# Masking by matmul moved to earlier tiles, and a new order of turns, values and maxima, in a fused attention kernel

## What was changed

The list of walls has 14 tiles in place of 15 and lies earlier: tiles 1, 3, 4, 6 and 7 now get walls, tiles 8, 11, 15, 18, 22, 24, 28 and 30 lose theirs, tiles 23 and 29 are new as well, and 9, 10, 12, 14, 17, 20 and 26 keep theirs. The wall matmul leaves the score and is issued by itself, at the end of the step that follows its score, with its own semaphore (walled) for the exponential. ScalarE takes the exponentials of tiles 1 and 2 later. In step 15 the values come before the score of tile 20, the turns of groups 3 to 7 come at the end of steps 3, 7, 12, 15 and 19 in place of inside steps 4, 8, 12, 16 and 20, and VectorE reads the second maximum in step 15 in place of 14. The diff, cut to its core:

```diff
-WALL_TILES = (8, 9, 10, 11, 12, 14, 15, 17, 18, 20, 22, 24, 26, 28, 30)
+WALL_TILES = (1, 3, 4, 6, 7, 9, 10, 12, 14, 17, 20, 23, 26, 29)
 WALL = 2.0 ** 36
...
 BOUND_STEP = 13
+TURN_STEPS = {3: 3, 7: 4, 12: 5, 15: 6, 19: 7}
...
         scores_ready, exp_ready, masked = sem("scores_ready"), sem("exp_ready"), sem("masked")
-        wall_ready, absent_done = sem("wall_ready"), sem("absent_done")
+        wall_ready, absent_done, walled = sem("wall_ready"), sem("absent_done"), sem("walled")
         hi_ready, lo_ready, summed, sums_ready = (sem("hi_ready"), sem("lo_ready"), sem("summed"),
...
             to_unit(1)
+            absences(1)
             scale(0)
+            absences(3)
             y_scales(3)
             to_unit(2)
+            absences(4)
             y_scales(4)
             to_unit(3)
-            absences(8)
+            absences(6)
+            absences(7)
             absences(9)
-            absences(10)
             y_scales(5)
             to_unit(4)
-            absences(11)
+            absences(10)
+            fold(0)
             absences(12)
...
             to_unit(5)
-            fold(0)
             absences(14)
-            absences(15)
+            fold(1)
             y_scales(7)
...
             absences(17)
-            fold(1)
-            absences(18)
+            fold(2)
             scale(1)
...
             absences(20)
-            fold(2)
             to_unit(7)
-            absences(22)
             fold(3)
+            absences(23)
             fold(4)
-            absences(24)
             fold(5)
...
             fold(6)
+            absences(29)
             fold(7)
-            absences(28)
             pool.wait_ge(var_done, 1)
             pool.tensor_tensor(half_rstd[:], var4[:], neg_half[:, 0:NT], ALU.pow).then_inc(half_rstd_done, 1)
-            absences(30)
...
-                act.wait_ge(scores_ready, t + 1)
+                if t in WALL_TILES:
+                    act.wait_ge(walled, WALL_TILES.index(t) + 1)
+                else:
+                    act.wait_ge(scores_ready, t + 1)
                 act.activation(weights_of(t), scores[t % SLOTS][:], ACT.Exp,
...
             exp_scores(0)
-            exp_scores(1)
-            exp_scores(2)
             y_hi(1)
             weights_hi(0)
-            exp_scores(3)
+            exp_scores(1)
             act.wait_ge(y_scale_done, 1)
             v_hi(0, 1)
+            exp_scores(2)
             v_hi(1, BATCH)
             for t in range(LAG + 1, MT):
-                if t > LAG + 1:
-                    exp_scores(t)
+                exp_scores(t)
                 weights_hi(t - LAG)
...
             weights_lo(0)
-            mask(1)
             v_lo(0, 1, 1)
...
                 mask(t)
-                if t == BOUND_STEP + 1:
+                if t == BOUND_STEP + 2:
                     y_max(turned, 1)
...
                     y_bound(MT, 1)
-                if t == BOUND_STEP + 2:
+                if t == BOUND_STEP + 4:
                     dve.wait_ge(y_scale_done, 2)
...
                     pe.wait_ge(y_split, t // HALF + 1)
-                last = pe.matmul(s[:], yt_lo[:, tile], xt_hi[:], start=False, stop=t not in WALL_TILES)
-                if t in WALL_TILES:
-                    pe.wait_ge(wall_ready, 1)
-                    pe.wait_ge(absent_done, WALL_TILES.index(t) + 1)
-                    last = pe.matmul(s[:], wall[:], absent[:, WALL_TILES.index(t), :], start=False, stop=True)
-                last.then_inc(scores_ready, 1)
+                pe.matmul(s[:], yt_lo[:, tile], xt_hi[:], start=False,
+                          stop=t not in WALL_TILES).then_inc(scores_ready, 1)
+
+            def add_wall(t):
+
+                i = WALL_TILES.index(t)
+                pe.wait_ge(absent_done, i + 1)
+                pe.matmul(scores[t % SLOTS][:], wall[:], absent[:, i, :], start=False,
+                          stop=True).then_inc(walled, 1)
...
             pe.matmul(sums[0][:, 0:P], ones[:], ymax_diag[:], start=True, stop=True).then_inc(ymax_spread, 1)
+            pe.wait_ge(wall_ready, 1)
+            add_wall(1)
             score(3)
-            keep_warm(scores[4], 3)
+            keep_warm(scores[4], 2)
             score(4)
-            keep_warm(turned, 2)
+            add_wall(3)
+            keep_warm(turned, 1)
             for t in range(MT):
-                if 0 < t < MT - AHEAD:
+                if 0 < t < MT - AHEAD and t != EARLY_TILES - 1:
                     score(t + AHEAD)
-                b = t // BATCH + 2
-                if t % BATCH == 0 and 2 < b < BATCHES:
-                    if t == BOUND_STEP - 1:
-                        pe.wait_ge(ymax_done, 2)
-                    turn(b)
                 if t < MT - 2:
...
                     turn(2)
+                if t == EARLY_TILES - 1:
+                    score(t + AHEAD)
+                if t + AHEAD - 1 in WALL_TILES:
+                    add_wall(t + AHEAD - 1)
+                if t in TURN_STEPS:
+                    if t == BOUND_STEP - 1:
+                        pe.wait_ge(ymax_done, 2)
+                    turn(TURN_STEPS[t])
                 if t == BOUND_STEP - 2:
...
```

## The computation

```python
h = maximum(layernorm(x), 0)
cos = l2norm(h) @ l2norm(y).T
masked = cos + (1.0 - adj) * -1e10
P = softmax(masked, axis=-1)
out = x + 0.5 * (P @ y) + 0.5 * h
```

## Where the time went without the edit

| what | value |
|---|---|
| runs of the kernel before | 74.26 and 76.2 us, median 75.23 |
| the profiled execution's own time | 74.01 us |
| its span, slowest core (core 3) | 72.2 us |
| spans of the eight cores | 70.2 to 72.2 us |
| mean granted clock, core 3 and the others | 0.974; 0.991 to 1.000 |
| TensorE matmuls busy | 60.7 us, 84% |
| VectorE busy | 58.2 us, 81% |
| ScalarE busy | 52.4 us, 73% |
| GpSimd busy | 46.5 us, 64% |
| TensorE busy in each 5 us from 15 us on | 4.19, 3.98, 4.65, 5.00, 4.71, 4.31, 4.88, 5.00, 5.00, 5.00 |

### One profiled run, no edit

One profiled execution on the slowest core, in us unless ns is written; L12 is line 12 of the kernel. 1 busy time (PEld: TensorE's weight loads), 2 busy tenths in 40 slices (PEclk: granted clock), 3 DMA queues, 4 the chain that ended last, 5 costly groups with the idle time before them and its releaser, 6 DMA issues.

```text
span 72.2 us, 1634 instructions; the slowest of 8 cores (70.2 to 72.2 us)
## 1 busy us (share of the span) xinstructions
PE 60.7 (84%) x559; PEld 40.5 (56%) x559; DVE 58.2 (81%) x142; ACT 52.4 (73%) x133; POOL 46.5 (64%) x63
## 2 busy tenths in 40 slices
PE   0299459999679689999999499999999999999900
PEld 0132233462547358667776277785768677699900
DVE  0374599729999999999999998499996996989460
ACT  6164689479879994999898269869997988993000
POOL 5704658229778009999999999999993998000000
PEclk9999995699999999999999999999999999999999
DMA  0898999999998999999940000000000000000012
GB/s 5 175 188 196 357 354 229 218 304 397 408 324 322 347 327 320 299 347 331 329 184 18 0 0 5 0 9 0 0 0 0 0 0 9 0 0 5 0 57 89
DMA packets 3608, 11.11 MB, mean 154 GB/s; under 512 B 400, under 2 KB 912, under 8 KB 3600
## 3 DMA queue, kind: packets, MB, share of 16 engines
q1 hardware_dynamic: 3600, 11.01, 48.1%
HBM read 10.75 MB, written 0.26 MB: 152 GB/s over the span
## 4 chain that ended last, share of the span: by engine, by line
PE 43%; DVE 28%; issue 9%; DMA 7%; ACT 5%; POOL 3%; SPq 1%; DVEq 1%
DVE w_lo L471 9%; DMA y_sb<-y 7%; PE scores L601 6%; PE sums L632 6%; PE sums L634 6%; PE scores L604 6%; PE sums L635 6%; PE scores L607 6%; DVE scores L464 5%; DVE v L434 4%; DVE squares_y L412 4%; PE scores L611 2%; POOL unit_scale_y L228 2%; DVE yt_lo L430 2%; PE turned L643 2%
## 5 line engine op out<-in xcount | busy, mean ns | idle before, releaser
L632 PE MATMUL sums<-v,w_hi 128*128 128x129 f16 x128 | 23.4, 220 | 0.8 <-DVE v L434 0.8
L634 PE MATMUL sums<-v,w_hi 128*128 128x128 f16 x128 | 23.5, 222 | 0.0
L635 PE MATMUL sums<-v,w_lo 128*128 128x129 f16 x128 | 23.4, 218 | 0.0
L471 DVE SCALAR_TENSOR_TENSOR w_lo<-scores,w_hi 128x512 f16<-128x512 f32 x32 | 21.5, 682 | 1.4 <-ACT w_hi L353 1.4
L342 ACT ACTIVATE scores<-scores 128x512 f32<-128x512 f32 x32 | 19.0, 594 | 2.1 <-PE scores L607 1.6
L353 ACT ACTIVATE w_hi<-scores 128x512 f16<-128x512 f32 x32 | 18.8, 597 | 0.5 <-DVE scores L464 0.5
L601 PE MATMUL scores<-xt_hi,yt_hi 128*128 128x512 f16 x32 | 12.9, 404 | 2.5 <-DVE w_lo L471 2.3
L632 PEld LDWEIGHTS sums<-v,w_hi 128*128 128x128 f16 x128 | 12.3, 96 | 3.8 <-issue 1.2
L634 PEld LDWEIGHTS sums<-v,w_hi 128*128 128x128 f16 x128 | 12.4, 97 | 2.6
L604 PE MATMUL scores<-xt_lo,yt_hi 128*128 128x512 f16 x32 | 12.9, 402 | 0.0
L607 PE MATMUL scores<-xt_hi,yt_lo 128*128 128x512 f16 x32 | 12.7, 396 | 0.0
(11 more groups left out here) (80 smaller groups left out, 78.0 us busy)
## 6 DMA issues: line engine op xcount, KB each, us to landing
adj<-adj_t SPq DMA_DIRECT2D x16, 512.0 KB, 18.0
y_sb<-y SPq DMA_DIRECT2D x3, 512.0 KB, 11.5
y_sb<-y SPq DMA_DIRECT2D x2, 256.0 KB, 5.6
x_sb<-x SPq DMA_DIRECT2D x2, 128.0 KB, 2.8
out<-result SPq DMA_DIRECT2D x2, 128.0 KB, 1.7
```

The lines of the kernel that those rows point to most:

```text
L471: dve.scalar_tensor_tensor(w_lo[:, t % W_SLOTS, :], weights_of(t), PSCALE, w_hi[:, t % W_SLOTS, :], ALU.mult, ALU.subtract).then_inc(lo_re ...
L632: pe.matmul(bank[:, o:o + ACC_W], hi, high, start=(t == 0 and j % PER_BANK == 0), stop=False, skip_group_check=True)
L634: pe.matmul(bank[:, o:o + D], hi, low, start=False, stop=False, skip_group_check=True)
L635: return pe.matmul(bank[:, o:o + ACC_W], lo, high, start=False, stop=(t == MT - 1), skip_group_check=True)
```

## Measured

Change in run time: +9.7%.

The changed kernel is slower: 81.69 us median of 11 runs (80.71 to 82.64), against 74.48 us for the kernel before (10 runs). The ratio is 1.097, with a 95% interval of 1.091 to 1.103.

The account below looks back on a forecast made before the run. VectorE and TensorE were taken to share the limit, TensorE alone towards the end. Gains of 1.2 and 0.65 us make 1.85; less 0.4, about 1.4 to 1.5 us, giving 73.7 us, range 72.3 to 75.4.

Parts of the forecast that it names:

- I take back 0.4 us: Loss of 0.4 us: walled tiles' exponentials wait for walls a step after the score; ScalarE gets tiles 1 and 2 later.
- The strongest way to end slower: Late walls hold back ScalarE's queue, masks in a row starve TensorE, folds meet VectorE twice more: about 77 us; slower: 0.11.
- the masks in a row: In the last third, two masks in a row on VectorE starve TensorE; part of the 77 us case, no size alone.
- the dearer meetings with folds: GpSimd folds meet VectorE operations twice more; such an operation took 1.79 us against a mean of 0.88.
- The term of 1.2 us for earlier walls: Up to tile 15 VectorE has 7 masks, not 9; five go where TensorE waited for it: about 1.2 us less.
- The term of 0.65 us for fewer late walls: From tile 17 on TensorE has 5 walls in place of 8: about 0.65 us less on the path.
- Counted as zero: The new place of the second maximum, of the turns and of the values in step 15: no effect.
- The meetings with folds: VectorE operations that meet a GpSimd fold; the folds move, so meetings may fall better or worse, with no net size given.

## Afterwards

### Why the prediction was wrong

The forecast was 73.7 us with a range of 72.3 to 75.4. The time was 81.69 us against 74.48 before, 9.7% slower. The forecast took its gain off 75.23 us, the median of two runs; ten runs gave 74.48, from which the same gain would have led to about 73.0 us.

**The main cause is the place of the wall matmul.** It now stands behind the values of the step after its score. TensorE works through its matmuls in order, so the wall of tile t waits until w_lo of tile t-4 is there, then for the score of tile t+1 (about 0.65 us) and the values of tile t-4 (about 0.69 us). ScalarE works in order too: behind the exponential of tile t stands w_hi of tile t-2 (that of tile 27 had its masked input at 64.19 us and started at 67.23, behind the exponential of tile 29), and VectorE's w_lo of tile t-2 and then TensorE's score of tile t+3 wait for that. At tile 29 the exponential began 3.1 us after its score did, where the unwalled tile 31 of the kernel before needed 0.9 us, and ScalarE and VectorE each stood 1.88 us. On a core with the full clock the exponentials waited 13.0 us for walls, against 3.2 us for their inputs when from tile 6 on each wall stood directly behind its score. That edit alone took the kernel from 1.097 to 1.016 times the kernel before, which is 6.0 us of 74.5; on cores with the full clock it took the median span from 78.6 to 71.2 us, where the kernel before had 70.6. The late walls put alone into the kernel before, with its own list, made it 15.5% slower. With the walls still a step late but ahead of the values the ratio was 1.030: about 5.0 us of the 6.0 come from the place behind the values and 1.0 us from the place behind the next score (5.4 and 2.0 us of the 7.4 on cores with the full clock).

The Trainium skill, in TensorE: Matmul & The Clock Gate, under Step-by-step: what each phase is for, says that "the MATMULs themselves stay in program order" and only weight loads are pulled ahead. The trace agrees: tile 29's wall matmul started at 66.32 us, in its place behind the last value matmul (66.27 us), though GpSimd had made its operand by 51.8 us.

**The step that failed** is the term "I take back 0.4 us" for exponentials that wait for the late wall. The mechanism was named, and I sized it as if it hid behind other work; for the walls from tile 6 on it measured about 6.0 us. The other half of the term, ScalarE's later exponentials of tiles 1 and 2, was not put back alone. The strongest way to end slower named late walls that hold back ScalarE's queue, which was right, but got a chance of 0.11 and a time of 77 us; the masks in a row and the dearer meetings with folds that it joined to them are not needed for the loss. The busy times misled me: with VectorE and TensorE near full I priced the work that moved, and did not follow one tile round the chain. Five score banks let TensorE run five tiles ahead of w_lo. In the new order the exponential of a walled tile cannot start before w_lo four tiles back, the next score and the values are done, so more than one of the five is given back at each walled tile.

**The term of 1.2 us for earlier walls** was real and did not last. The score of tile 5 started 1.2 us earlier (16.73 against 17.90 us), with the early walls and ScalarE's new order of the first tiles together. By tile 7 the lead was gone in the changed kernel (20.85 against 20.86 us), where ScalarE stood 1.45 us ahead of the exponential of tile 4, whose wall's operand GpSimd was making from 17.58 to 18.51 us. With the walls directly behind their scores TensorE itself stood 1.6 us for the operand of tile 6. I had not counted what GpSimd must finish before an early wall.

**The term of 0.65 us for fewer late walls** hardly came. With the new list, walls behind their scores and the old orders, tiles 17 to 31 took 21.76 us between the starts of their scores, against 21.99 before: 0.23 us, the same within 0.02 us on each core with the full clock. Why the rest was lost was not tested. With those walls and orders the kernel as a whole took 1.018 times the kernel before, so the list, with the start and GpSimd's order that came with it, had no gain to give.

**Counted as zero and near zero:** the order of step 15, the turns and the second maximum. Putting them back gave 1.103 against 1.097 with late walls, and 1.018 against 1.016 with walls behind their scores: no difference beyond the intervals, which are 0.01 to 0.02 to either side.

**The meetings with folds** fell about as before: the value splits' mean went from 883 to 940 ns, 0.5 us over nine. A split that met a fold took 1.78 us, another without one 0.75 us. The Trainium skill, in SBUF — State Buffer, under Who interferes with whom, says that a VectorE instruction with two SBUF inputs contends with a GpSimd instruction that reads SBUF. Both did here, and the record of 1.78 us agrees; but a split of the same size took 0.74 us beside GpSimd's last additions (1.69 us for two, of 128x256 and 128x128 elements), so not every such meeting cost time here.

**What stays open:** the 1.6 to 1.8% that are left with the walls behind their scores. On cores with a granted clock of 1.000, over all executions, the median span is 71.2 us against 70.6 for the kernel before on that chip, and with the old orders 70.6 (8 cores) against 70.45 (20 cores). So about half of it is in the order of work with the new orders, and hardly any with the old ones; the rest is in the cores that lag. In the profile with the old orders three of eight cores dropped to the lower clock right after the wait for tile 6's operand, and a core that did started the score of tile 10 at 28.54 us, against 26.83 on one that did not. A fourth core dropped earlier, at 10 to 14 us, and in the profile with the new orders all three drops came at 8 to 14 us. Whether the wait raises the share of such cores over many runs was not tried.

### What to carry to other kernels

When an operation is taken out of a block and issued later on an in-order engine, price everything that stands ahead of it in the queue, and then what stands behind its reader in the reader's queue; its own duration says little. Count how many tiles the ring of buffers lets the first engine run ahead, and follow one tile once round the ring: here 1.3 us of matmuls put ahead of a 0.22 us one at each of eleven walled tiles cost 6 us, with busy times that moved by 2 us at most. A wait names the last thing it waited for, and not what that thing had waited for: the longest wait for a wall, 3.3 us, seemed to come from the rescaled values ahead of it, but with the wall moved ahead of them 2.6 us of it stayed, since the next score, also ahead of it, was waiting for w_lo. The time of the slowest core did not change, and the other cores gained about 1 us; moving all the walls ahead of the values gained 5.0 us. So look at the undisturbed cores too when the slowest core shows nothing.

### What was not expected of the hardware

A wait of TensorE in mid-kernel can be followed by the lower clock on some cores only. In the kernel with the new list, walls behind their scores and the old orders, three cores showed a granted clock of 0.50 from 22 to 24 us after TensorE had been busy 1.9 to 2.4 of 4 us. Four others, busy 1.9 to 2.3 of the same 4 us, kept 1.00. One that dropped was level with one that did not before the wait (tile 6 at 18.61 and 18.55 us) and 1.7 us behind by tile 10 (28.54 and 26.83 us).
